# Stack rows in element-major order, the maximum's DMAs on ScalarE's queue, and the low part of the inputs on one engine

## The diff under test

Three things change. In a stack, the copies that one DMA writes are put side by side for each element (element, copy) in place of one copy after the other (copy, element); q and k do so alike. The three DMAs that bring the maximum into the stack are issued by ScalarE, as a step of its own in the plan, and no longer by SyncE; the first pass of scores and the transposition of the maximum stand 1.3 units earlier in the plan. VectorE computes the low part of the inputs whole for batches 1 to 3, where GpSimd did the last quarter; for batch 0 GpSimd still does it.

```diff
-        at += [(t - HR - 3.6 + HR * k / len(s_items), "score_max", r, *s) for k, s in enumerate(s_items)]
-        at.append((t - 3.3, "max_t", r))
-
-        at += [(t - 23.4, "proj_q", r), (t - 21.2, "proj_k", r), (t - (19.0 if r >= 2 else 21.1), "load", r)]
+        at += [(t - HR - 4.9 + HR * k / len(s_items), "score_max", r, *s) for k, s in enumerate(s_items)]
+        at += [(t - 4.6, "max_t", r), (t - 3.5, "max_in", r)]
+
+        at += [(t - 23.4, "proj_q", r), (t - 21.2, "proj_k", r), (t - 18.9, "load", r)]
...
# SyncE, load_stacks
-                    sp.dma_start(k_st[rows, r % STACKS], parts_dram[1, r, 0:repeat].rearrange("a (d h) t -> (a d) h t", d=DK)
+                    sp.dma_start(k_st[rows, r % STACKS], parts_dram[1, r, 0:repeat].rearrange("a (d h) t -> d a h t", d=DK)
                                  ).then_inc(k_stacked[r % STACKS], 16)
-                    sp.dma_start(q_st[rows, r % STACKS], parts_dram[0, r, src].rearrange("(d h) t -> d h t", d=DK).unsqueeze(0)
-                                 .broadcast_to([repeat, DK, HR, T])).then_inc(q_stacked[r % STACKS], 16)
+                    sp.dma_start(q_st[rows, r % STACKS], parts_dram[0, r, src].rearrange("(d h) t -> d h t", d=DK).unsqueeze(1)
+                                 .broadcast_to([DK, repeat, HR, T])).then_inc(q_stacked[r % STACKS], 16)
...
-                    sp.wait_ge(x_lo_pool, r + 1)
+                    sp.wait_ge(x_lo_pool, 1)
...
-                if kind == "max_t":
-                    sp.wait_ge(m_step, 4 * (r + 1))
-                    sp.wait_ge(q_stacked[r % STACKS], 16 * 3 * (r // STACKS + 1))
-                    for n in range(3):
-                        sp.dma_start(q_st[ROWS + n:ROWS + n + 1, r % STACKS]...
-                                     m_part[:, n]
-                                     ).then_inc(m_stacked[r % 2], 16)
...
# GpSimd
-                if kind == "split_x":
+                if kind == "split_x" and r == 0:
                     pool.wait_ge(x_hi_done, r + 1)
                     pool.tensor_tensor(x_lo[:, KC - 1], x_raw[:, KC - 1], x_hi[:, KC - 1].bitcast(F32), ALU.subtract)...
...
# ScalarE
+                if kind == "max_in":
+
+                    act.wait_ge(m_step, 4 * (r + 1))
+                    act.wait_ge(q_stacked[r % STACKS], 16 * 3 * (r // STACKS + 1))
+                    for n in range(3):
+                        act.dma_start(q_st[ROWS + n:ROWS + n + 1, r % STACKS]...
+                                      m_part[:, n]).then_inc(m_stacked[r % 2], 16)
...
# VectorE, batches 1 to 3
-                    dve.tensor_tensor(x_lo[:, :-1], x_raw[:, :-1], x_hi[:, :-1].bitcast(F32), ALU.subtract).then_inc(x_lo_done, 1)
+                    dve.tensor_tensor(x_lo[:], x_raw[:], x_hi[:].bitcast(F32), ALU.subtract).then_inc(x_lo_done, 1)
...
# TensorE, projections
-                            pe.wait_ge(x_lo_pool, r // PER_BATCH + 1)
+                            pe.wait_ge(x_lo_pool, 1)
```

More of the change, by code:

```diff
@@ L269, in _ @@
                     load_stacks(r)
-                if kind == "max_t":
-                    sp.wait_ge(m_step, 4 * (r + 1))
-                    sp.wait_ge(q_stacked[r % STACKS], 16 * 3 * (r // STACKS + 1))
-                    for n in range(3):
-                        sp.dma_start(q_st[ROWS + n:ROWS + n + 1, r % STACKS].rearrange("o h (i t) -> o (h i) t", i=TILES),
-                                     m_part[:, n]
-                                     ).then_inc(m_stacked[r % 2], 16)
                 if kind == "zero":
@@ L381, in _ @@
                         act.activation(probs[:, head % SLOTS, c0:c1], ps_e[e % 3][:, 0:c1 - c0], ACT.Exp).then_inc(exp_done, 1)
+                if kind == "max_in":
+                    act.wait_ge(m_step, 4 * (r + 1))
+                    act.wait_ge(q_stacked[r % STACKS], 16 * 3 * (r // STACKS + 1))
+                    for n in range(3):
+                        act.dma_start(q_st[ROWS + n:ROWS + n + 1, r % STACKS].rearrange("o h (i t) -> o (h i) t", i=TILES),
+                                      m_part[:, n]).then_inc(m_stacked[r % 2], 16)
                 if kind == "pv":
```

## The computation

```python
# attention: 32 heads of 16 elements, window 128, blocks of 128 queries
q, k, v = heads(x @ Wq.T), heads(x @ Wk.T), heads(x @ Wv.T)
scores = einsum('bhnrd,bhncd->bhnrc', qb, kw) * scale          # a block and the block before it
scores = where(valid, scores, finfo.min)                       # 0 <= query - key <= 128
out = einsum('bhnrc,bhncd->bhnrd', softmax(scores), vw)
...
x = layernorm(x + attention(x))
x = layernorm(x + cross_attention(x, ctx))
x = layernorm(x + ffn(x))      # x @ W.T + sparse corrections, values scattered by mask_idx
```

## The kernel as it stood

| | before |
|---|---|
| median of three runs | 1033.07 us |
| profiled execution, its own time | 1035.98 us |
| span of its records | 1034.2 us |
| TensorE (PE) busy | 762.3 us, 74% |
| VectorE (DVE) busy | 570.8 us, 55% |
| ScalarE (ACT) busy | 336.7 us, 33% |
| GpSimd (POOL) busy | 173.7 us, 17% |
| mean granted TensorE clock | 0.871 of full speed |

### Its profile

How to read it: one execution, slowest core, us unless ns; L and a number is a source line. 1 busy time by engine, 2 the same in 40 slices (tenths; PEclk the granted TensorE clock), 3 DMA queues, 4 the chain that set the end, 5 groups by cost and what they waited for, 6 DMA issues and landing times. The chain is left out here.

```text
span 1034.2 us, 14949 instructions
## 1 busy us (share of the span) xinstructions
PE 762.3 (74%) x5125; PEld 587.7 (57%) x5125; DVE 570.8 (55%) x1988; ACT 336.7 (33%) x590; POOL 173.7 (17%) x167
## 2 busy tenths in 40 slices
PE   4569688798989339988857789898992259999500
PEld 3447476576768226756535577777772148888400
DVE  4266657476676216666515866666646962222175
ACT  4004334233334214434434413122113623333112
POOL 2001000132222230000000101010001332222274
PEclk9679989888999759989888999999996559999855
DMA  8435767454454313333025040202013435555376
GB/s 258 120 100 154 213 182 200 99 108 126 105 117 106 63 17 94 105 107 100 18 73 204 20 163 22 81 1 77 5 41 127 157 116 166 166 164 162 106 225 218
DMA packets 72925, 121.18 MB, mean 117 GB/s; under 512 B 13395, under 2 KB 42835, under 8 KB 69779
## 3 DMA queue, kind: packets, MB, share of 16 engines
q1 hardware_dynamic: 62563, 101.47, 33.2%
q0 software_dynamic: 10288, 18.75, 7.8%
HBM read 75.66 MB, written 44.04 MB: 116 GB/s over the span
## 5 line engine op out<-in xcount | busy, mean ns | idle before, releaser
L438 DVE CUSTOM_DVE_ANT_0 masked<-ps_s,mask 128x256 bf16<-128x256 f32 (+1 forms) x512 | 169.8, 386 | 151.6 <-PE ps_s L561 146.7
L381 ACT ACTIVATE probs<-ps_e 128x512 f32<-128x512 f32 (+1 forms) x256 | 125.6, 542 | 100.5 <-PE ps_e L587 98.6
L561 PE MATMUL ps_s<-k_st,q_st 96*128 96x256 bf16 (+1 forms) x512 | 90.2, 281 | 45.7 <-DMA q_st<-parts_dram 30.5
L580 PE MATMUL ps_e<-q_st,k_st 99*128 99x256 bf16 (+1 forms) x512 | 96.2, 270 | 3.9 <-DMA q_st<-m_part 3.9
L333 POOL DMA_INDIRECT s_dram<-e_value,e_index x32 | 50.6, 1582 | 218.4 <-DMA s_dram<-e_value,e_index 133.0
L1261 DVE TENSOR_TENSOR l_lo<-ps_x,l_hi 128x512 fp32r<-128x512 f32 x39 | 27.0, 691 | 98.8 <-ACT l_hi L1162 98.8
L561 PEld LDWEIGHTS ps_s<-k_st,q_st 96*128 96x128 bf16 x512 | 40.0, 105 | 65.0 <-DMA q_st<-parts_dram 35.0
L580 PEld LDWEIGHTS ps_e<-q_st,k_st 99*128 99x128 bf16 x512 | 47.4, 102 | 36.5 <-issue 12.7
L359 ACT ACTIVATE parts<-ps_g 128x512 bf16<-128x512 f32 x32 | 19.1, 597 | 140.9 <-PE ps_g L548 136.0
L548 PE MATMUL ps_g<-x_lo,w_hi 128*128 128x512 f32 x128 | 37.0, 413 | 33.6 <-POOL x_lo L337 33.6
L623 PE MATMUL ps_o<-probs,v_sb 128*17 128x256 f32 (+1 forms) x1024 | 60.9, 383 | 0.3 <-ACT probs L381 0.3
(11 more groups left out here) (231 smaller groups left out, 1581.8 us busy)
## 6 DMA issues: line engine op xcount, KB each, us to landing
parts_dram<-parts SPq DMA_DIRECT2D x32, 384.0 KB, 10.3
y_dram<-s_raw SPq DMA_DIRECT2D x39, 256.0 KB, 2.0
s_dram<-zeros SPq DMA_DIRECT2D x16, 512.0 KB, 7.2
s_raw<-s_dram SPq DMA_DIRECT2D x16, 512.0 KB, 4.0
k_st<-parts_dram SPq DMA_DIRECT2D x16, 384.0 KB, 4.9
q_st<-parts_dram SPq DMA_DIRECT2D x16, 384.0 KB
x_raw<-in_x_t SPq DMA_DIRECT2D x4, 1024.0 KB, 14.0
k_st<-parts_dram SPq DMA_DIRECT2D x16, 256.0 KB, 5.2
```

Source lines behind the costliest of these rows:

```text
L381: act.activation(probs[:, head % SLOTS, c0:c1], ps_e[e % 3][:, 0:c1 - c0], ACT.Exp).then_inc(exp_done, 1)
L438: last = dve.tensor_tensor_reduce(out=masked[:, s % 2, n * width:(n + 1) * width], in0=ps_s[s % 2][:, n * width:(n + 1) * width], in1=mask ...
L561: mm = pe.matmul(ps[:, n * width:(n + 1) * width], q_st[0:ROWS, r % STACKS, h, i * P:(i + 1) * P], k_st[0:ROWS, r % STACKS, h, (i + 1) * P ...
L580: mm = pe.matmul(ps_e[e % 3][:, c0:c0 + width], k_st[0:MROWS, r % STACKS, h, j * P:(j + 1) * P], q_st[0:MROWS, r % STACKS, h, j * P:j * P ...
```

## Expected

TensorE was taken to carry the attention stage's path. From 1033 us, 34 off for GpSimd's quarter, 10 off for the stacks and 2 added for VectorE gave 991, then 989 us with a warmer TensorE; range 968 to 1004 us.

## Measured

Faster: a run takes 4.6% less time than it did.

The changed kernel takes 988.18 us, the median of four runs (983.21 to 989.6), against 1034.32 us for the kernel before (1030.44 to 1039.21). The ratio is 0.9543 with a 95% interval of 0.9488 to 0.9598: faster by 46 us.

A forecast was written before the change was run, and what follows sets the result against it.

The forecast's parts named there:

- I count the full 33.6 us: Attention stage: TensorE's largest single wait, for GpSimd's quarter of the low part behind 32 scatters, goes entirely; 34 us off.
- the stack DMAs are spread by element, so I take 10 us off: Attention stage: of TensorE's 30.5 us wait for the stacks in seven pieces, 10 us go; the start's part stays.
- few us more: TensorE's clock: restarting TensorE warm may give a few us more, taking the sum from 991 to 989 us.
- I count this as nothing: Attention rounds: three maximum DMAs, 1.8 us of issue on mostly idle ScalarE, with TensorE's 3.9 us row wait, net nothing.
- The lost lead: Attention rounds: first pass of scores 1.3 units earlier, a unit being 3.6 us, leaves loads 4.6 us less lead each round.
- The strongest way to the other side: Attention: stacks land no sooner, lost lead costs 70 us over 15 rounds against 34 gained, 1069 us; slower given 0.02.

## Review

### Why the prediction was right in its time and wrong in its sum

**The time.** 989 us was forecast, 44 us less, and 988.2 us measured, 46 us less, within the range of 968 to 1004 us. That the two agree is luck. Measured part by part, from 1034 us: the new order of the stacks' rows takes 62 us off, giving VectorE the last quarter of the inputs' low part takes another 20 us off, the plan's new times put 28 us back and ScalarE's queue perhaps 8 us. The forecast had 10 us for the stacks, 34 us for the quarter and nothing for the plan, and the errors cancel.

**The main cause.** What makes the kernel faster is the order of the rows in the stacks, the rows of parts of q and k that each round reads back from DRAM. With that alone the kernel before takes 972.5 us, 62 us less; with the old order put back, the changed kernel takes 1024.1 us. In the old order two of a round's three q loads have their 3 or 2 copies as the slowest dimension, and in their tail two or three of the 16 DMA engines work. Cut into stretches of 1 us, the second pass of scores (the one that gives the exponents) has a DMA share of 0.10 to 0.21, two or three engines, in 114 of 456 stretches before and in 16 of 397 with the order alone changed. In the new order the slowest dimension is the 16 elements, and the engines work and stop together. With the order alone the last k load of a stack lands 9.1 us after its issue where it took 17.1 us. What shares those engines lands sooner as well: the index rows after 6.0 for 13.4 us, the atoms (weights of the routed part) after 5.9 for 12.5 us. In the second pass TensorE is 42 us less idle (39.0 for 81.2 us) and its matmuls take 16 us less busy time (358.6 for 374.7 us), at a mean granted clock of 0.96 for 0.89.

**"The change gives the quarter to VectorE ... I count the full 33.6 us."** TensorE waited 33.6 us for the quarter of the inputs' low part that GpSimd computed behind its 32 scatters, and the forecast counted all of it. For the kernel before this was right: moving that quarter to VectorE, alone, gave 1001.6 us, 33 us less. It is not a term of the sum, though. The wait came of 32 scatters in a chain that ended too late, and the chain is made of DMAs. With the new order alone, GpSimd reached the piece at 324.7 us in place of 376.7 us and the wait was 15.0 us; with the quarter put back into the changed kernel the wait was 1.5 us and the time 983.4 us, no more than with the quarter moved. There TensorE itself comes later: it asks for the piece at 331.4 us, and at 311.6 us with the order alone. So the same move is worth 33 us before, 20 us after the order is changed (972.5 to 952.1 us), and nothing under the new plan and queue.

**"... the stack DMAs are spread by element, so I take 10 us off."** The step that failed, by its size: the order alone is worth 62 us. I counted only the wait that names the stacks, 30.5 us, of which 5.6 us are left with the order alone. The waits for the atoms (14.2 us) and for GpSimd (33.6 us) hung on the same engines under other names: with the order alone they fell to 0.4 and 15.0 us. The granted clock rose with the idle time gone; that the one follows from the other is argued from the rows. The forecast's "few us more" for TensorE's clock had no row behind it; the busy time of the second pass fell by 4.0 us in the changed kernel (374.7 to 370.7 us, at 0.95 for 0.89) and by 16 us with the order alone.

**The plan's 1.3 units and the queue, "I count this as nothing".** The forecast put the earlier first pass of scores and the move of the maximum's DMAs to ScalarE at nothing. This failed too: with order and quarter alone the kernel takes 952.1 us, with the new plan as well 979.9 us, with ScalarE's queue as well 988.2 us. The plan's new times cost 28 us. In the second pass TensorE is idle for 32.4 us with them and for 22.9 us without, and busy for 372.1 us and 356.9 us, at a mean granted clock of 0.94 and 0.98; the pass starts 2.2 us later besides. In six rounds the new plan puts the transposition of the output on a bank of PSUM, the memory that matmuls write to, that VectorE is not done with, which gives six waits, 9.9 us together, that the old plan lacks; at each of them the granted clock falls from 1.00 to 0.50 (its lower level, 1.2 for 2.4 GHz) within the wait or soon behind it, and the second pass is below full clock at ten places for five. The time order is shown; a run that takes these waits out of the new plan was not made, and the plan's moves were not tried apart. The lost lead that I feared hardly shows: in the second pass TensorE waits 0.8 us for the stacks, and only at the start did the longest wait for them rise, from 3.8 to 8.3 us. The queue's 8 us are not settled, as the intervals of the two ratios overlap.

**"The strongest way to the other side", 1069 us**, supposed that the stacks do not land sooner and that the lost lead is paid in every round, 15 times 4.6 us. With the old order under the new plan and queue they did not land sooner, and the kernel took 1024.1 us: 22.5 us over the 1001.6 us of the quarter's move alone, about a third of the 70 us. Even that is not lost lead by the waits: those for the stacks are 30.5 us in eight pieces there and 28.6 us in six with the quarter's move alone. The new plan's cost with the new order, 28 us, is as large.

### What to carry to other kernels

Look at the DMA share in short stretches, not in its mean: here long tails at two or three sixteenths went with loads whose slowest dimension was 2 or 3, so the slowest dimension of both access patterns is the first thing to look at. A short wait can cost more than its length: here the granted clock fell within or soon after each of six new waits of 1.3 to 3.4 us. Waits with different names can have one cause, and gains read off such waits don't add up; a part is worth what it gives with the others in place. When a change has several parts and lands on its forecast, measure the parts alone: here the order of the rows and the quarter's move together are 36 us faster than the whole change.

### What was not expected of the hardware

A load on two or three engines (35 to 81 GB/s in its tail) goes with later landings for DMAs of other lines and of another engine's queue: a scatter issued by GpSimd lands after a median of 4.5 us before and 3.5 us with the order of the rows alone changed. The whole chain of 32, from the start of the first scatter to that of the last, took 190.7 us before (185.0 to 375.7 us) and 160.6 us with the order alone changed (163.0 to 323.7 us); it took 150.6 us in the changed kernel (173.3 to 323.9 us) and 187.4 us with the old order put back into that (192.2 to 379.6 us).
